# Zero rows under the dense input of a DLRM tower, so that every matmul of the first top layer contracts 128 rows

## The diff under test

The dense input and the 16 rows of W_top1 that belong to it are filled up on the host with 112 rows of zeros and loaded on 128 partitions. The matmul at L349 takes all partitions of both tiles, so it now contracts 128 rows instead of 16. Each of the two loads grows from 32 KB to 256 KB. The order of all instructions stays.

```diff
+def to_partitions(a):
+
+    return np.concatenate([a, np.zeros((P - a.shape[0], a.shape[1]), a.dtype)])
...
-        w_td = sb("w_td", [DENSE, M1])
-        dense_sb = sb("dense_sb", [DENSE, B])
+        w_td = sb("w_td", [P, M1])
+        dense_sb = sb("dense_sb", [P, B])
...
-    give("w_td_in", w_top1[J + K2:])
-    give("dense_in", np.asarray(inputs["dense_ctx"]).T)
+    give("w_td_in", to_partitions(w_top1[J + K2:]))
+    give("dense_in", to_partitions(np.asarray(inputs["dense_ctx"]).T))
```

## The program it belongs to

```python
e = stack([tbl_f[ids[:, f]] for f in range(39)], axis=1)      # 512 x 39 x 32
conv1 = einsum('bid,bjd,ijk->bkd', e, e, W1)                  # 128 outputs
hidden1, final1 = conv1[:, :64], conv1[:, 64:]
conv2 = einsum('bid,bjd,ijk->bkd', e, hidden1, W2)            # 128 outputs
z = sum(concatenate([final1, conv2], axis=1), axis=2)         # 512 x 192
h = concatenate([z, dense_ctx], axis=1)                       # dense_ctx: 512 x 16
h = maximum(h @ W_top1 + b_top1, 0)                           # W_top1: 208 x 512
h = maximum(h @ W_top2 + b_top2, 0)                           # W_top2: 512 x 256
y = h @ W_top3                                                # 512 x 1
```

## The kernel as it stood

| | |
|---|---|
| three timed runs | 294.87, 295.0, 297.62 us |
| profiled execution, its own time | 294.53 us |
| its span in the profile | 292.7 us |
| mean granted clock of TensorE | 0.971 |
| TensorE matmul busy | 246.9 us (84%) |
| VectorE, ScalarE, GpSimd busy | 172.2, 148.2, 184.9 us |
| L297 waited for z of VectorE (L550) | 42.6 us |
| DMA queue of the weights (q10) | 3.57 MB |

### Profiler output for the unedited kernel

The page is one execution under the profiler, slowest core; times in us unless marked ns, Lnnn a source line. Parts: engine busy times, 40 slices in busy tenths (PEclk is TensorE's granted clock), DMA queues, the critical chain, the costliest instruction groups (busy, mean ns, idle before and its releaser), DMA issues. The chain is left out here.

```text
span 292.7 us, 4487 instructions
## 1 busy us (share of the span) xinstructions
PE 246.9 (84%) x1555; PEld 155.1 (53%) x1555; DVE 172.2 (59%) x343; ACT 148.2 (51%) x334; POOL 184.9 (63%) x176
## 2 busy tenths in 40 slices
PE   0005878977999899998899999998799799999996
PEld 0001423534447386574468386574357276679985
DVE  4764557673872755762774764773863675687501
ACT  0000103266388186578369395687387365956401
POOL 3777777777777777777777777777777770000000
PEclk9999979979999999799599999999999999999999
DMA  7845476566655676555766665655765754610000
GB/s 241 272 115 170 127 244 204 146 190 177 213 166 146 200 232 191 162 162 164 229 191 177 186 189 166 207 172 161 222 173 139 228 162 137 186 52 2 0 2 0
DMA packets 36084, 47.58 MB, mean 163 GB/s; under 512 B 7062, under 2 KB 28146, under 8 KB 35934
## 3 DMA queue, kind: packets, MB, share of 16 engines
q1 hardware_dynamic: 29082, 41.13, 44.9%
q0 software_dynamic: 5504, 2.61, 6.5%
q10 hardware_dynamic: 1476, 3.57, 3.5%
HBM read 29.23 MB, written 5.15 MB: 117 GB/s over the span
## 5 line engine op out<-in xcount | busy, mean ns | idle before, releaser
L286 POOL DMA_INDIRECT xg<-table_in,idx x172 | 184.7, 1074 | 55.8 <-issue 52.1
L550 DVE TENSOR_TENSOR z<-ops 117x384 f32<-117x384 f32 (+1 forms) x308 | 146.5, 539 | 96.0 <-DMA ops<-spill 56.2
L297 PE MATMUL ps_h<-z,w_pair 117*64 117x384 f32 (+1 forms) x616 | 139.4, 529 | 42.8 <-DVE z L550 42.6
L297 PEld LDWEIGHTS ps_h<-z,w_pair 117*64 117x64 f32 x616 | 55.9, 145 | 115.7 <-DVE z L550 70.2
L448 ACT COPY hx<-ps_t 128x384 f32<-128x384 f32 (+1 forms) x22 | 10.4, 473 | 88.0 <-PE ps_t L307 88.0
L329 PE MATMUL ps_g<-xdiag,hx 128*103 128x156 f32 x256 | 37.5, 296 | 0.0
L329 PEld LDWEIGHTS ps_g<-xdiag,hx 128*103 128x103 f32 x256 | 34.0, 169 | 0.0
L456 ACT COPY xdiag<-ps_x 32x234 f32<-32x234 f32 x80 | 27.8, 348 | 0.7
L461 ACT COPY gram_g<-ps_g 64x240 f32<-64x240 f32 (+1 forms) x43 | 24.7, 574 | 2.8 <-PE ps_g L329 2.2
L335 PE MATMUL ps_f<-gram_g,w_c 128*128 128x144 f32 (+3 forms) x200 | 24.7, 279 | 0.0
L335 PEld LDWEIGHTS ps_f<-gram_g,w_c 128*128 128x128 f32 x200 | 24.0, 191 | 0.4 <-ACT gram_g L462 0.3
(11 more groups left out here) (64 smaller groups left out, 96.5 us busy)
## 6 DMA issues: line engine op xcount, KB each, us to landing
ops<-spill SPq DMA_DIRECT2D x63, 351.0 KB
ops<-xg SPq DMA_DIRECT2D x84, 117.0 KB
spill<-xg SPq DMA_DIRECT2D x42, 117.0 KB
xg<-table_in,idx POOLq DMA_INDIRECT x172, 3.1
ops<-xg SPq DMA_DIRECT2D x21, 96.0 KB
w_c<-w_c_in ACTq DMA_DIRECT2D x1, 1280.0 KB, 6.3
w_t<-w_t_in ACTq DMA_DIRECT2D x2, 512.0 KB, 8.8
w_f<-w_f_in ACTq DMA_DIRECT2D x1, 640.0 KB, 7.6
```

Of the source, the lines that this page charges most:

```text
L286: gp.indirect_dma_start(out=xg[:, c % XG_SLOTS, n * D:(n + 1) * D], out_offset=None, in_=table, in_offset=bass.IndirectOffsetOnAxis(ap=idx ...
L297: mm = pe.matmul(ps_h[s * J:(s + 1) * J, c % 2, 0:half], w_pair[:, t, :], z[:, (TILES * c + t) % Z_SLOTS, s * half:(s + 1) * half], start= ...
L550: dv.tensor_tensor(z[:, k % Z_SLOTS, cols], ops[:, c % 2, a, cols], ops[:, c % 2, b, cols], ALU.mult).then_inc(z_made, 1)
```

## Measured

Run time went down by 1.1%.

The changed kernel took 292.8 us (median of six runs, 290.42 to 293.65); the kernel before, beside it, 295.48 us. The ratio is 0.9891, with a 95% interval from 0.9842 to 0.9939. Run again later beside 23 runs of the kernel before it gave 0.9945 (0.9911 to 0.9979). Both intervals hold a gain of 0.6 to 0.9%, 1.8 to 2.6 us.

A forecast was written before the change was run, and what follows sets the result against it. TensorE was taken to be the only engine on the chain in the tail, and the chain at group 2 until it waits for z. 295.0 - 1.6 (tail) - 1.1 (group 2) = 292.3 us; range 291.0 to 294.4.

The forecast's parts named there:

- The tail: First top layer of the last group: 4.70 us become 12 x 0.26 = 3.12, a gain of 1.6 us, wholly on the path.
- Group 2: Its first top layer: 4.50 us become 2.88, but only about 1.0 to 1.1 us count before TensorE waits for z.
- Groups 0 and 1: Their first top layers: 3.2 us saved together, all expected to go into TensorE's waits for z.
- The loads: Two loads grow by 448 KB, about 1.9 us of DMA in the first 15 us; counted as 0.
- the way to 296 us: Stretch from 231 us: one more 7.3 us slice at half the granted clock costs some 3.7 us, leaving 296.0 us.

## Review

### Why the prediction was right, and which of its terms were off

The prediction was 292.3 us, 2.7 less than before, from two places; the kernel took 292.8 us (ratio 0.9891, interval 0.9842 to 0.9939), and in a second set of runs 292.76 (0.9945, 0.9911 to 0.9979).

**Main cause.** TensorE pays about 0.2 us for each change between matmuls on 16 rows and matmuls on 128 rows, and each group's first top layer had eight such changes; on 128 rows there are none. In the last group (the tail), where TensorE alone is the chain that ends last, that layer fell from 4.70 to 3.34 us. The prediction read this cost from pairs of passes of 0.45 us beside pairs of 0.26, and it holds. With 16 rows kept but the four matmuls on the dense input put side by side, the layer took 3.53 us and the dense pairs 0.26. With other numbers of rows, a tile of 144 columns took 1.13 us on 64 rows, as on 16, and 0.74 on 96; a tile of 72 columns took 0.96 us on 32 rows, as on 16; and the tail on 65 rows took 3.35 us. The Trainium skill, "TensorE: Matmul & The Clock Gate", in "Why this matters for your kernels", has a single matmul on 32 rows take the time of one on 128; the pairs on 16 rows, with the 0.26 us of pairs on 128, agree.

**The tail.** Predicted 1.6 us, measured 1.36 in every profile with 128 rows there. The mis-sized term is the length after the change, which the prediction took as twelve pairs of 0.26 us, 3.12 in all: the first pair follows a wait for VectorE's copy of fin1 and takes 0.50 us whether it has 16 or 128 rows, so one of the eight costs stays. Widening the tail alone gave a ratio of 0.997 (0.9935 to 1.0004), too wide to weigh 1.36 us; its size rests on the stretch in the profiles. With the dense matmuls side by side, 1.17 us shorter there, the kernel's ratio was 1.0005 (0.9969 to 1.0041), which leaves those out by a hair; why is open.

**Group 2** (the third). Predicted 1.1 of its 1.6 us, since TensorE would run into the wait for z, the operand that VectorE makes for the next products. It does, but how soon differs from one execution to the next. In the changed kernel's first profile VectorE's last ten pieces of z for that chunk begin at 252.33 and take 4.78 us (as where ten stand alone), and the products end 0.90 us after them. There z held TensorE back; with only the three earlier groups widened it did so too, and the distance was 0.91. In the profile of before the same distance is 258.84 less 257.45, 1.39 us, so TensorE had about 0.5 us to give, not the 1.0 to 1.1 that the prediction took. It had taken the end of a row of twelve pieces, the last two of which belong to the next chunk, as it had allowed for with a "perhaps", and need not be waited for, and it left out the distance of 0.9 us that remains even when TensorE waits; the two slips point in opposite ways and did not cancel. In three other profiles with 16 rows in group 2 the slack was about 0.2, 0.7 and 1.6 us. Four profiles with a short layer there gave 1.56 us (the second profile of the changed kernel), 1.13, 0.27 (96 rows) and, by estimate, nothing (its first profile, where TensorE would have waited for z with 16 rows as well). The prediction's 1.1 lies inside this spread by luck, above its mean of about 0.7; its reading of that one profile was wrong by a factor of two.

**Groups 0 and 1.** Predicted to be lost in waits for z, and nothing of them reached the end. At group 1 TensorE started the next products 0.87 us earlier, and they stretched from 4.74 to 5.59 us, so that the next step began at 190.43 instead of 190.44. With the zero rows loaded and 16 used, the chain that ends last can be followed back to the first gather, and TensorE is not on it before 230.95 us, long after both groups; with the dense matmuls side by side it is on it only from 209 to 218 us, also behind both. Widening all three earlier groups and not the tail gave a ratio of 0.9988 (0.9948 to 1.0028), far from the 0.985 that all three in full would give. Their own step was over-sized at 3.2 us: group 0, with 72 columns, saves 0.29 us a tile, 1.2 in all. The sum of waits for z did not grow by the 3.2 us of the prediction, nor by the 2.8 that the two layers gave, but went from 42.6 to 43.0 us; here the lost time shows as products that take longer, not as idle time ahead of them.

**The loads.** 448 KB more, counted as 0: with them loaded and not used the ratio was 0.9985 (0.9939 to 1.0031). That agrees with 0, but a cost of up to 0.9 us or a gain of up to 1.8 stays possible.

**The sum.** 1.36 us from the tail and about 0.7 us from group 2 (the mean of the four slacks, 0.5, 1.6, 0.2 and 0.7, and also of the four gains, 1.56, 1.13, 0.27 and 0) make 2.1 us, a ratio of 0.993. It lies in both measured intervals. Both terms were forecast too large, so that the first set of runs gave just the predicted 2.7 us is luck in part. Whether the rest of the first ratio, 0.9891, is anything but scatter was not settled; the second set, 0.9945, speaks for scatter. A further slice at a low clock in the last stretch, the way to 296 us, is not in the profile of the change: from 231 us on its page shows 9 throughout.

### What to carry to other kernels

A short matmul of 64 rows or fewer between matmuls of 128 costs two changes of shape, some 0.4 us in float32 pairs of 150 columns; fill it up to 65 rows or more, or put all short ones side by side, and leave alone those whose gain ends in a wait. Count such a gain only where the chain runs through TensorE, and for each place ask how far the next operand's arrival lets TensorE run ahead: a slack that reads 0.5 us in one execution was anything from nothing to 1.6 us in the others. Where the total scatters by more than the effect, stretches between fixed events of the chain (here 28.23 and 23.93 us, the same to 0.01 us) decide what totals cannot.

### What the runs showed of the hardware

- The cost of a change depends on the width. With 144 and 152 columns two changes cost 0.39 us, with 72 columns 0.29 (0.96 less 0.67 us a tile).
- The border lies between 64 and 65 rows: 64 rows 1.13 us a tile, 96 rows 0.74; 65 rows 3.35 us for the tail's four tiles, 128 rows 3.34. Each of these was seen in one execution.
- In the tail the first pair of passes after a wait of TensorE takes 0.50 us instead of 0.26, and a change of shape at that point costs nothing more (0.49 with 16 rows, 0.50 with 128).
